# Expert tiles that are full early come first: loads that start before all rows are scattered

**Profile.** How to read it: one execution, slowest core, us unless ns; L and a number is a source line. 1 busy time by engine, 2 the same in 40 slices (tenths; PEclk the granted TensorE clock), 3 DMA queues, 4 the chain that set the end, 5 groups by cost and what they waited for, 6 DMA issues and landing times.

```text
span 275.9 us, 5316 instructions
## 1 busy us (share of the span) xinstructions
PE 176.0 (64%) x1281; PEld 114.5 (42%) x1282; DVE 188.7 (68%) x931; ACT 139.4 (51%) x349; POOL 106.5 (39%) x203
## 2 busy tenths in 40 slices
PE   1591059806693001494377895089999999998691
PEld 0240024202231001382221332059999999996440
DVE  2852999999990671798895557048888888872044
ACT  5541048603360303239649981048888888882033
POOL 8400040000000002301577777325888888877000
PEclk9998558965598555555577999559999999999989
DMA  6003999999335000000011111122233232300545
GB/s 200 11 1 96 108 307 380 418 419 390 67 73 91 7 1 1 1 2 1 30 48 48 51 58 48 48 62 81 80 92 92 90 85 90 86 8 3 160 144 152
DMA packets 35522, 28.49 MB, mean 103 GB/s; under 512 B 15059, under 2 KB 31281, under 8 KB 35493
## 3 DMA queue, kind: packets, MB, share of 16 engines
q1 hardware_dynamic: 29190, 13.93, 20.6%
q10 hardware_dynamic: 3807, 9.98, 9.2%
q0 software_dynamic: 2496, 4.24, 4.7%
HBM read 12.57 MB, written 16.48 MB: 105 GB/s over the span
## 4 chain that ended last, share of the span: by engine, by line
DVE 29%; POOL 27%; issue 15%; PE 11%; DMA 9%; ACT 3%; DVEq 1%; ACTq 1%; SPq 1%; POOLq 0%
POOL expert_dram L664 14%; POOL sorted_dram L643 11%; DVE arena_b L1137 7%; DVE edge L1128 4%; DVE arena_f L1132 3%; PE bank L1074 3%; DVE arena_c L1129 3%; DVE arena_f L1139 2%; PE bank L880 2%; PE bank L882 2%; DMA arena_c<-expert_dram 2%; DVE stats L1083 1%; PE bank L916 1%; DMA choice_dram<-arena_f 1%; POOL result_weight L650 1%
## 5 line engine op out<-in xcount | busy, mean ns | idle before, releaser
L664 POOL DMA_INDIRECT expert_dram<-arena_d,result_place x46 | 47.7, 1037 | 13.8 <-issue 12.4
L825 ACT ACTIVATE arena_f<-bank,tile_bias 128x256 f32<-128x256 f32 x92 | 36.2, 474 | 2.8 <-PE bank L983 2.2
L981 PE MATMUL bank<-down_hi,arena_d 128*128 x184 | 33.0, 219 | 1.0 <-DVE arena_g L1399 1.0
L982 PE MATMUL bank<-arena_a,up_hi 128*128 128x256 f16 (+1 forms) x108 | 33.4, 309 | 0.0
L1399 DVE TENSOR_TENSOR arena_g<-arena_f,arena_d 128x512 f16<-128x512 f32 x46 | 31.9, 694 | 1.6
L983 PE MATMUL bank<-down_hi,arena_g 128*128 x184 | 32.8, 219 | 0.0
L982 PE MATMUL bank<-down_lo,arena_d 128*128 x184 | 32.8, 219 | 0.0
L618 POOL COPY met_at<-arena_b 32x3 f16 (+1 forms) x26 | 3.9, 181 | 69.2 <-DVE arena_b L1197 65.0
L1137 DVE TENSOR_TENSOR_SCAN arena_b<-arena_c,edge,arena_a 64x33 f32<-64x33 f32 x92 | 25.6, 279 | 4.5 <-DMA arena_a<-dist_dram 4.5
L981 PE MATMUL bank<-arena_d,up_hi 128*128 128x256 f16 x92 | 26.1, 284 | 0.1
L1397 DVE CAST arena_d<-arena_f 128x512 f16<-128x512 f32 x46 | 19.6, 427 | 9.3 <-ACT arena_f L825 7.8
(11 more groups left out here) (241 smaller groups left out, 464.0 us busy)
## 6 DMA issues: line engine op xcount, KB each, us to landing
sorted_dram<-x ACTq DMA_DIRECT2D x1, 8450.0 KB, 30.5
arena_g<-sorted_dram SPq DMA_DIRECT2D x23, 130.0 KB
arena_d<-in_L_ffn_up_w SPq DMA_DIRECT2D x6, 256.0 KB, 4.9
arena_d<-in_L_ffn_down_w SPq DMA_DIRECT2D x5, 256.0 KB, 4.9
x_sb<-in_x SPq DMA_DIRECT2D x4, 256.0 KB, 4.4
arena_b<-expert_dram SPq DMA_DIRECT2D x4, 256.0 KB, 5.0
arena_c<-expert_dram ACTq DMA_DIRECT2D x4, 256.0 KB, 5.9
out<-x_sb SPq DMA_DIRECT2D x4, 256.0 KB, 2.3
```

The source lines that it names most:

```text
L664: pool.indirect_dma_start(out=expert_dram.ap(), in_=y_row[:, j % Y_SLOTS, n, :], in_offset=None, out_offset=bass.IndirectOffsetOnAxis(ap=p ...
L825: last = act.activation(hid[:, k, m, cols], banks[UP_BANK + HALVES * k + m][:, cols], ACT.Gelu, bias=bias, scale=1.0 / WSCALE)
L981: pe.matmul(o, a_hi, b_hi, start=start, stop=False)
L982: pe.matmul(o, a_hi, b_lo, start=False, stop=False)
```

**Old kernel.**

| what | value |
|---|---|
| median of 3 runs | 277.46 us (276.71 to 278.37) |
| the profiled execution | 277.58 us, span 275.9 us |
| busy: PE, DVE, ACT, POOL | 176.0, 188.7, 139.4, 106.5 us |
| POOL indirect DMAs to the sorted table (L643) | 32, 1.0 us each, from 132.9 to 175.1 |
| routing slots of batches 1 to 3 written (DVE L1318) | 140.5 |
| shared expert: ACT gelu (L803), ACT cast (L806), DVE subtraction (L1378), each of 128x512 | 0.69, 0.63, 0.69 us |
| first expert matmul (PE L981) | 181.61 |
| start of the down pass of two tiles in turn | 207.19, 210.06 |
| PE clock granted in 168 to 176, 176 to 184, 184 to 190 | 0.79, 0.50, 0.81 |
| PE busy in the same stretches | 1.38, 3.74, 6.00 us |
| last indirect DMA of results (POOL L664) | 254.76 |

**Reference program.**

```
x = x + align(ctx_1024, layernorm(x))       # x: 4 x 512 x 128; distances, a warping path, rows summed along it
x = x + ffn(layernorm(x))

def ffn(x):                                 # E = 8 experts, top 2 of them, H = 128, I = 512
    scores = sigmoid(x @ gate_w + bias)     # 2048 tokens x 8
    top_scores, top_idx = top_k(scores, 2)
    w = zeros.at[token, top_idx].add(top_scores / (sum(top_scores) + 1e-6))
    eo = gelu(x @ up_w[e] + up_b[e]) @ down_w[e] + down_b[e]      # per expert
    combined = sum over e of eo * 0.1 * w[:, e]
    shared = (gelu(x @ sw_up + sb_up) @ sw_down + sb_down) * 0.1
    out = shared + combined
    return out / (max(abs(out)) + 1e-6)     # per token
```

**Modification.** The tiles' order is computed differently: tiles of 256 rows that are full with the rows of batches 0 to 2 come first, then the rest. At least five are full by then (`FULL_FIRST` is 5 for these sizes), so the first five loads wait for the 24 scatters of batches 0 to 2, and only the sixth waits for all of them. Six homes for loaded rows replace two; a home is used again when the results of its tile have landed, because place and weight are now read from it directly instead of from copies that GpSimd made. Rows are scattered as fp16 high and low halves, which takes the split out of the expert stage; ScalarE and VectorE take turns in copying the transposes. Second copies of the rows are made by DMA instead of GpSimd. Padding is written by nine small DMAs behind each expert's last row, not over the whole table. Five of the shared expert's sixteen casts move from ScalarE to VectorE, and the work of making the tables is laid between the shared expert's pieces. The path of batch 3 moves to GpSimd.

```diff
-CAPACITY = B * S
+CAPACITY = B * S + ET
+ROW_HOMES = 6
+EARLY_BATCHES = B - 1
+FULL_FIRST = -(-(TOP * EARLY_BATCHES * S - E * (ET - 1)) // ET)
...
+        def cast_by_dve(n):
+            return n >= 3 and n % 3 == 0
...  # SyncE
             sp.wait_ge(table_ready, 2)
-            sp.wait_ge(scattered, 16 * TOP * TILES)
-            for k in range(SLOTS):
-                load(k, k)
-            for j in range(SLOTS, EXPERT_TILES):
-                sp.wait_ge(xT_in_psum, j - SLOTS + 1)
-                sp.wait_ge(place_kept, j - SLOTS + 1)
-                load(j, j % SLOTS)
+            sp.wait_ge(early_scattered, 16 * TOP * EARLY_BATCHES * TPB)
+            for j in range(EXPERT_TILES):
+                if j == FULL_FIRST:
+                    sp.wait_ge(pads_out, 16 * (E + 1))
+                    sp.wait_ge(late_scattered, 16 * TOP * (B - EARLY_BATCHES) * TPB)
+                if j >= ROW_HOMES:
+                    done = j - ROW_HOMES
+                    sp.wait_ge(y_row_out[done % Y_SLOTS], 16 * PARTS * (done // Y_SLOTS + 1))
+                load(j, j % ROW_HOMES)
...  # GpSimd
-            for b in range(B - 1):
-                second_copy(b)
...
+            pool.tensor_tensor(row_lo[:, batch_tiles(0)], y2[:, batch_tiles(0), :], row_hi[:, batch_tiles(0)], ALU.subtract
+                               ).then_inc(row_lo_by_pool, 1)
...
+            for k in range(TOP):
+                pool.wait_ge(slots_ready, k + 1)
+                scatter(k, range(TPB), early_scattered)
+            for k in range(TOP):
+                pool.wait_ge(slots_ready, TOP + k + 1)
+                scatter(k, range(TPB, EARLY_BATCHES * TPB), early_scattered)
+            for k in range(TOP):
+                scatter(k, range(EARLY_BATCHES * TPB, TILES), late_scattered)
+
             for j in range(EXPERT_TILES):
-                if j + ahead < EXPERT_TILES:
-                    keep_place(j + ahead)
-                pool.wait_ge(place_kept, j + 1)
                 pool.wait_ge(y_row_ready, j + 1)
                 for n in range(PARTS):
-                    place_of = result_place[:, j * PARTS + n:j * PARTS + n + 1]
+                    place_of = x_row[:, j % ROW_HOMES, n, H:H + 1].bitcast(U32)
...  # ScalarE
             deviation(0)
             normalise(0)
             deviation(1)
+            turned_high(0)
+            high_rows(0)
+            deviation(2)
+            squash(0)
             normalise(1)
-            turned_high(0)
-            deviation(2)
             deviation(3)
-            squash(0)
...
+                    if not cast_by_dve(n):
+                        act.wait_ge(s_gelu_done, n + 1)
+                        act.activation(shared_hi[b][:, c, :], shared_g[:, n % 2, :], ACT.Copy).then_inc(s_hi_ready, 1)
...  # TensorE
-                for n in range(PARTS):
-                    mm = pe.transpose(banks[XT_BANKS[k]][:, n * P:(n + 1) * P], x_row[:, k, n, 0:H], ident[:])
+                for half in range(HALVES):
+                    for n in range(PARTS):
+                        mm = pe.matmul(banks[XT_BANKS[k]][:, half * ET + n * P:half * ET + (n + 1) * P],
+                                       x_row[:, home, n, half * H // 2:(half + 1) * H // 2].bitcast(F16), ident16[:],
+                                       start=True, stop=True)
...  # VectorE
+            low_rows(2)
+            low_rows(3)
...
+            for e in range(E):
+                routed(dve.tensor_tensor(turns, turn_of[:, e].unsqueeze(1).to_broadcast([P, EXPERT_TILES, TILES_EACH]),
+                                         tile_no[:].unsqueeze(2).to_broadcast([P, EXPERT_TILES, TILES_EACH]), ALU.is_equal))
+                routed(dve.tensor_reduce(of_expert[:, :, e], turns, AX_X, ALU.add))
+                if e % 2 and e < E - 1:
+                    shared_half(9 + e // 2)
...
+            def keep_turned(j, k):
+                dve.wait_ge(xT_in_psum, j + 1)
+                dve.tensor_copy(xT[:, k, :], banks[XT_BANKS[k]][:]).then_inc(xT_by_dve, 1)
...
             dve.memset(bias_of_tile, 0.0).then_inc(bias_cleared, 1)
-            for j in range(SLOTS):
-                x_low(j, j)
+            keep_turned(0, 0)
             for j in range(EXPERT_TILES):
                 hid_halves(j, j % SLOTS)
-                if j + SLOTS < EXPERT_TILES:
-                    x_low(j + SLOTS, j % SLOTS)
+                if j + SLOTS < EXPERT_TILES and j % 2 == 0:
+                    keep_turned(j + SLOTS, j % SLOTS)
```

More of the change, by code:

```diff
@@ L195, in build @@
         exceeds = sb("exceeds", [P, E, TILES_EACH])
-        tiles_of = sb("tiles_of", [P, E])
-        tiles_upto = sb("tiles_upto", [P, E])
-        tiles_before = sb("tiles_before", [P, E])
+        full = sb("full", [P, E, TILES_EACH])
+        full_upto = sb("full_upto", [P, E, TILES_EACH])
+        rest_upto = sb("rest_upto", [P, E, TILES_EACH])
+        ones_each = sb("ones_each", [P, E * TILES_EACH])
+        turn_of = sb("turn_of", [P, E, TILES_EACH])
+        row_from_pad = sb("row_from_pad", [P, E, TILES_EACH])
+        column_of = sb("column_of", [P, E, TILES_EACH])
+        own_turn = sb("own_turn", [P, 1])
+        early_full = sb("early_full", [P, E])
+        found = sb("found", [P, E * TILES_EACH])
+        found2 = sb("found2", [P, E * TILES_EACH])
         place = sb("place", [P, TILES, E])
         slot = sb("slot", [P, TOP, TILES], U32)
[L201 to L208, removed]
+        end_row = sb("end_row", [1, E], U32)
+        tile_row_f = sb("tile_row_f", [EXPERT_TILES, 1])
+        tile_row = sb("tile_row", [EXPERT_TILES, 1], U32)
+        tile_column = sb("tile_column", [EXPERT_TILES, 1], U32)
+        of_expert = sb("of_expert", [P, EXPERT_TILES, E])
+        biased = sb("biased", [P, EXPERT_TILES, E])
         yT_hi = arena_a[:, 0:TILES * P // 2].bitcast(F16)
@@ L346, in build @@
         slots_ready = sem("slots_ready")
+        ends_ready = sem("ends_ready")
         table_ready = sem("table_ready")
[L348 to L352, removed]
+        pads_out = sem("pads_out")
+        early_scattered = sem("early_scattered")
+        late_scattered = sem("late_scattered")
+        row_hi_ready = sem("row_hi_ready")
+        row_lo_by_pool = sem("row_lo_by_pool")
+        row_lo_ready = sem("row_lo_ready")
+        second_places = sem("second_places")
+        second_in = [sem(f"second_in{b}") for b in range(B)]
+        pool_held = sem("pool_held")
+        path_by_pool = sem("path_by_pool")
+        x_row_in = [sem(f"x_row_in{k}") for k in range(ROW_HOMES)]
         xT_in_psum = sem("xT_in_psum")
-        xT_hi_ready = sem("xT_hi_ready")
-        xT_ready = sem("xT_ready")
+        xT_by_dve = sem("xT_by_dve")
+        xT_by_act = sem("xT_by_act")
         up_done = sem("up_done")
@@ L365, in build @@
         s_hi_ready = sem("s_hi_ready")
+        s_hi_by_dve = sem("s_hi_by_dve")
         s_hid_ready = sem("s_hid_ready")
@@ L439, in read_results, with casts_by_act @@
                                  ).then_inc(by_token_in[b], 16)
+        def cast_by_dve(n):
+            return n >= 3 and n % 3 == 0
+        def casts_by_act(n):
+            return sum(not cast_by_dve(k) for k in range(n + 1))
         def summed(n):
@@ L525, in _, with pad @@
-            for j in range(SLOTS, EXPERT_TILES):
-                sp.wait_ge(xT_in_psum, j - SLOTS + 1)
-                sp.wait_ge(place_kept, j - SLOTS + 1)
-                load(j, j % SLOTS)
-                if j == SLOTS:
+            def pad(first):
+                rows = sorted_dram.ap()[first, :].rearrange("(p n) d -> p n d", n=PARTS)
+                sp.dma_start(rows, padding[:]).then_inc(pads_out, 16)
+            sp.wait_ge(ffn_const_ready, 1)
+            pad(slice(PAD_ROW, PAD_ROW + ET))
@@ new lines, in _ @@
+            for b in range(B):
+                if b:
+                    sp.wait_ge(row_lo_ready, b)
+                else:
+                    sp.wait_ge(row_lo_by_pool, 1)
+                sp.dma_start(row_and_place2[:, batch_tiles(b), 0:H], row_and_place[:, batch_tiles(b), 0:H]
+                             ).then_inc(second_in[b], 16)
+            sp.wait_ge(ends_ready, 1)
+            for e in range(E):
+                pad(bass.ds(sp.value_load(end_row[0:1, e:e + 1], min_val=0, max_val=PAD_ROW - ET), ET))
@@ L530, in _ @@
                     sp.wait_ge(bias_cleared, 1)
-                if j < SLOTS + TILES:
-                    t = j - SLOTS
+                if j >= ROW_HOMES and j < ROW_HOMES + TILES:
+                    t = j - ROW_HOMES
                     sp.dma_start(bias_of_tile[t * E:(t + 1) * E, t * H:(t + 1) * H], down_b).then_inc(bias_in, 16)
@@ L580, in _ @@
             pool.memset(same_token[:], 1.0)
-            pool.memset(padding, 0.0)
+            pool.memset(padding[:], 0.0)
             pool.memset(not_earlier[:], 0.0)
@@ L599, in _ @@
             pool.memset(same_token[:, :, 0], 0.0)
-            pool.memset(padding.rearrange("p (r d) -> p r d", d=H + 2)[:, :, H], float(TOP * B * S))
```

(207 more changed lines are left out.)

87 lines of the change are left out of this document (42 added, 45 removed).

**Forecast.** VectorE's work was to bound the start, then loads waiting for landed results the expert stage: 277.5 - 9.3 (earlier first matmul and clock) + 7.9 (waiting loads) = 276.1 us, put at 275.0, range 267.5 to 281.0.

**Effect.** The kernel now needs 1.3% more time.

| | before | after |
|---|---|---|
| median | 277.33 us (13 runs, 274.88 to 278.37) | 282.4 us (13 runs, 278.95 to 286.98) |
| ratio | | 1.0133, interval 1.0091 to 1.0174 |
| the profiled execution | 277.58 us, span 275.9 | 279.52 us, span 277.8 |
| first expert matmul | 181.61 | 174.27 |
| first and last result scatter start | 189.98, 254.76 | 181.66, 258.12 |

The ratio leaves out six of the changed kernel's 13 executions, those more than 1.5% above its fastest (283.94 us and up), which is why the medians lie 1.8% apart and the ratio says 1.3%.

What follows compares the result with a forecast made beforehand.

Steps and rivals of the forecast that it cites:

- The earlier start: Before the experts: VectorE's 31 us of work, not the scatters, limits; first expert matmul at about 174, 7.3 us earlier.
- The clock: Start of the expert stage: TensorE, kept busy, gains about 2 us more from the clock.
- The circle: Expert stage: load j waits for landed results of tile j-6; 9.9 us per three tiles, +7.9 us over 18 tiles.
- The last correction: Expert stage: the loop may hide part of a landing, so the likeliest time was 275.0 us instead of 276.1.
- The sentence on the slower side: Slower case: landings 0.7 us longer beside other transfers, first tile at 177 through VectorE's table work: 283 us, chance 0.25.
- The tail: After the expert stage: its 21 us stay as they were.

**Why the prediction was wrong.**

**The outcome.** Forecast was 275.0 us in a range of 267.5 to 281.0, leaning to faster; measured is 282.4 us, 1.3% slower. The main cause of the slowdown is one wait: the load of tile j waits until the results of tile j-6 have landed in DRAM. That closes a circle (scatter of results, landing, load, transposes, down pass, ScalarE's copy, scatter of results three tiles on) of about 11.1 us. It may span only three tiles, while TensorE needs 2.87 us per tile. With seven homes for loaded rows instead of six, and nothing else changed, the kernel took 270.57 us; with five it took 319.2 us; with six homes and the wait put back to "transposed, and place and weight copied out" it took 268.61 us. So with the circle gone, the rest of the change makes the kernel 3.1% faster (ratio 0.9688, 0.9642 to 0.9733).

**The earlier start: right in time, not quite in its path.** The prediction said that the scatters would no longer be the limit, that VectorE's work after the routing would be (31 us, from slots at 141 to 142), and that the first expert matmul would come at 174, 7.3 us earlier. The routing slots were ready at 142.15, VectorE's memset ended at 172.44, 30.3 us later, and the matmul came at 174.27, 7.34 us earlier. VectorE did carry the chain, with one gap of 1.17 us, but only to the end of its last subtraction for the shared expert at 169.43. Then came TensorE's last shared down pass (2.8 us), ScalarE's copy, the transposes and VectorE's copy of them. The memset ran beside the down pass and held nothing back. The prediction put the down pass behind all 31 us; that its 174 was met to 0.3 us is in part luck. That the scatters were no longer the limit is shown: with all loads waiting for all scatters the first matmul came at 182.18 and the kernel took 291.9 us.

**The clock: right in kind, twice too large.** Before, the granted clock was 0.50 (the lower level, 1.2 GHz) from 176 to 184 and TensorE was busy 3.74 of these 8 us; in the changed kernel it was 1.00 (2.4 GHz) and TensorE was busy 7.09. The prediction gave this 2 us. From the first expert matmul to the first result scatter took 8.37 us before and 7.39 now. With the circle gone, the whole stage took 72.1 us against 73.15 before. Both pairs are about 1 us apart. The Trainium skill ("TensorE: Matmul & The Clock Gate", "What's actually happening") says that the throttled state is the default and activity releases it; these two stretches agree, 0.50 in the one where TensorE mostly waited and 1.00 in the one where it mostly worked.

**The circle: right mechanism, size too small. This is the step that failed.** The sum had 9.9 us for three tiles, so 3.3 us per tile, and +7.9 us over 18 tiles (worked out exactly, it gives 7.6 to 7.7). The trace has 11.26, 11.19, 11.20 and 10.58 us in the four turns that can be read whole, 11.06 in the mean, 3.7 us per tile. What the circle cost the stage can be read from the kernels that it doesn't hold back: 83.85 us against 72.9 with seven homes and 72.1 with the copies put back, so 11 to 12 us instead of 7.9. Together with the clock's missing 1 us that accounts for the stage, which grew by 10.7 us, where 5.9 (7.9 less 2) had been forecast. The pieces, in us:

| piece | forecast | measured in the four turns |
|---|---|---|
| result scatter from start to landed | 2.2 | 2.73, 3.55, 2.85, 2.46 |
| SyncE until the load is out | 1.0 | 0.93, 0.89, 1.35, 0.89 |
| load landed | 2.2 | 2.82, 1.96, 2.25, 2.44 |
| transposes and down pass until ScalarE starts | 1.7 | 2.1 in each |
| ScalarE's copy, GpSimd's start, its second half | 2.74 | 2.68 |

The landing of the scatter was taken from two quiet moments (2.33 and 2.12 us); in these turns it took 2.46 to 3.55. A better number was there to be read: in the kernel before, the median over all 46 result scatters, from issue to landing, was already 2.5 us:

```profile
expert_dram<-arena_d,result_place POOLq DMA_INDIRECT x46, 2.5
```

The down pass was taken from a TensorE that was never starved, at 0.17 us for three matmuls; behind each stall the first ones came every 0.24 us.

**The last correction had the wrong sign.** Having summed to 276.1, the prediction took a further 1.1 us off, since the circle "may hide part of a landing". In this circle each step waits for the one before, and no turn read from the trace was shorter than 10.58 us: nothing was hidden. The sentence on the slower side named the right thing, landings 0.7 us longer, but left it out of the sum. Those of the result scatters were 0.7 longer in the mean (2.90 against 2.2), those of the loads 0.2 (2.37). Its other half, a first tile at 177, didn't happen.

**The tail: "stays" was 1.5 us off, in the kernel's favour.** From the last result scatter to the end it took 19.7 us against 21.1. The difference lies in TensorE's sums over the results, 7.35 us against 8.85. The forecast had put this term at nothing; it hid 1.5 us of what the circle cost.

**What is left open.** That a landing takes longer beside other transfers wasn't isolated. It fits the run with five homes, where transfers are rarer (a DMA share of 0.16 against 0.27 from 200 to 225) and eight of nine landings took 2.24 to 2.41 us. The profiled execution of the changed kernel took 279.52 us, 2.9 less than its median, and lies inside the predicted range; no trace shows what makes the slower ones slower. Its times scatter over 8 us (278.95 to 286.98), those of the kernel before, of seven homes and of the copies put back over 1 to 3.5; that varying landings do this through the circle is only argued.

**What to carry to other kernels.**

A buffer that is given free by the end of a chain makes a circle: add up the chain from "free" round to "free again" and divide by the number of tiles that it may span, and compare with the pace of the bound engine. Here 11.1 us over three tiles lost to 2.87 us per tile, over four it didn't. Take such durations from the busy stage and not from quiet moments, since in a circle that sets the pace every delay counts. Where a few bytes at the end of the chain hold a large buffer, copying them out (0.4 us per tile on GpSimd here) can be worth more than it costs, even on a busy engine.

**What was not expected of the hardware.**

An indirect scatter of 128 rows of 512 bytes to DRAM, 2.12 us from start to landed in the quiet tail, took 2.46 to 3.55 us in the circle's turns of the changed kernel. The Trainium skill ("DMA: Bandwidth & Descriptors", "Anatomy of one DMA — SWDGE (gpsimd) path") puts the fixed cost of a DMA at about 2.0 us, most of it the receipt of the write, slowest for HBM; the quiet case agrees, the busy ones are up to 1.5 us above it.

The clock in the tail came out in two ways. In the 5 us in which TensorE begins its sums over the results, from 6.3 us behind the start of the last result scatter, it was granted at 0.66 in the kernel before, with seven homes, with five, and with the copies put back; it was 1.00 in the changed kernel and in the one whose loads all wait for all scatters. The sums took 8.68 to 8.85 us in the first four and 7.17 and 7.35 in the other two. How busy TensorE had been in the expert stage doesn't sort them: from 200 to 225 it was busy 100% of the time before, with seven homes and with the copies put back, 86 and 87% in the two at full clock, but only 71% with five homes. Rows of the kernel with the copies put back and of the one whose loads all wait, about the same stretch behind the last result scatter:

```profile
252.00:257.00 5.00, 4.59 (x7) 2.00 (x8) 1.04 (x3) 0.74 (x3) 0.00 (x0) 0.66 0.94 283
```

```profile
275.00:280.00 5.00, 4.95 (x12) 2.21 (x13) 2.18 (x7) 1.21 (x5) 0.00 (x0) 1.00 0.84 251
```

No run here shows why.
